# Flagged rows prepared between the last gathered units, and attention turns ahead of value products

### What does this kernel compute?

```python
# layer 0: messages between connected nodes, weighted by adj
s = x @ msg_w[:, :D].T;  d = x @ msg_w[:, D:].T
messages = gelu(s[:, None, :] + d[None, :, :] + msg_b)
aggregated = einsum('ijd,ij->id', messages, adj)
new_feats = concatenate([x, aggregated], -1) @ upd_w.T + upd_b
h = gelu(new_feats) + x
out0 = layernorm(h) * ln_w + ln_b
# layers 1 and 2: five Chebyshev terms of adj @ x; one hop and a gated cell
# layer 3: masked attention with 4 heads of 32
attn = einsum('nhc,mhc->hnm', q, k) / sqrt(32)
alpha = softmax(where(adj == 0, -inf, attn))
out = einsum('hnm,mhc->hnc', alpha, v)      # then a gate between out and x @ Ws + bs
x = layernorm(x + out3)
```

### What does the change do?

The first layer: positions of the last tile's spill are computed one unit earlier, its pick and the flag prefix stand ahead of a step's sums, and flags are spread right behind them. The adj rows of the flagged nodes are loaded from GpSimd's queue between the two units of the last tile; ScalarE's rounding, VectorE's split, the picked messages and half of the erasing are put between the last adds. The one-hots of the rows are made on VectorE from the row numbers (which now count from 1) where TensorE turned them before. The products of the update weights with x are put between the dense scatters, and buffers of the loop move to other slots. In attention the turns stand ahead of the value products, which come one step earlier and wait by thirds for the copies.

```diff
-         (1, 1, 0, 1, 0, 0), (1, 0, 1, 0, 0, 1), (2,), (2,), (2,), (2,))
+         (1, 1, 0, 1, 0, 0), (1, 0, 1, 0, 0, 1), (2,), (2,), (1, 1), (2,))
...
-        adj_raw, sel_hot, pick_hot = slot(4), as_rows(slot(5)), as_rows(slot(6))
-        dense_msgs = [slot(7), slot(4)]
+        adj_raw, sel_hot, pick_hot = slot(4), as_rows(slot(4)), as_rows(slot(6))
+        dense_msgs = [slot(6), slot(8)]
...
# GpSimd
+            def load_rows(b):
+                hold(gp, s_picki, b + 1)
+                gp.indirect_dma_start(out=adj_raw, out_offset=None, in_=adj,
+                                      in_offset=bass.IndirectOffsetOnAxis(ap=rows_i[:, 0:1], axis=0)).then_inc(s_asel, 16)
...
                 for u in range(FIRST[n], FIRST[n + 1]):
+                    if u == FIRST[LAST_JOB] + 1:
+                        load_rows(0)
...
             def dense_batch(b):
-                hold(gp, s_picki, b + 1)
-                gp.indirect_dma_start(out=adj_raw, out_offset=None, in_=adj,
...
                 for k in range(2):
+                    if k == 1:
+                        hold(gp, s_erased, NQ)
+                        hold(gp, s_ut, 1)
...
# TensorE
                 for u in fed_in(step):
                     n = JOB_OF[u]
+                    if step == LAST_JOB and u == FED[step + 1] - 1:
+                        spill_positions(LAST_JOB)
...
                 hold(pe, s_dsum, b * RB + steps * STEP)
-                pe.transpose(psum[:, 2, 0:PT], agg_sel, eye).then_inc(s_dtr, 1)
+                pe.transpose(psum[:, 3, 0:PT], agg_sel, eye).then_inc(s_dtr, 1)
                 for q in range(NQ):
-                    for j in range(TPQ):
-                        ins = pe.transpose(psum[:, 4 + q, PT * j:PT * j + PT], pick_hot[:, TPQ * q + j, :], eye)
-                    ins.then_inc(s_dtr, 1)
...
+                    pe.matmul(psum[:, 4 + q, :], uT[:, 0:PT], xT[:, BANK * q:BANK * q + BANK], start=True, stop=True,
+                              skip_group_check=True)
+                    if q == 0:
+                        hold(pe, s_dcp, b + 1)
+                        scatter_dense(0)
+                    elif q == 1:
+                        scatter_dense(1)
+                    elif q == 2:
+                        scatter_dense(2)
+                        scatter_dense(3)
...
-                if n < STEPS:
-                    sum_units(n)
-                if 1 <= n <= NJ and JOBS[n - 1][0] == TILE:
-                    pick_spilled(n - 1)
-                if n == NJ - 1:
+                if n - 1 == LAST_JOB:
+                    pick_spilled(LAST_JOB)
                     flag_prefix()
                 if n == NJ:
                     pick_nodes(0)
+                if n < STEPS:
+                    sum_units(n)
+                if 1 <= n <= NJ and JOBS[n - 1][0] == TILE and n - 1 != LAST_JOB:
+                    pick_spilled(n - 1)
+                if n - 1 == LAST_JOB:
+                    flag_rows()
+                if n == NJ:
+                    pick_s(0)
                 if n == NJ + 1:
-                    flag_rows()
-            pick_s(0)
+                    turn_update_weights()
...
             def values(t, part):
-                if part == 0:
-                    pe.wait_ge(s_etA, 3 * H * (t + 1))
-                    pe.wait_ge(s_etV, H * (t + 1))
-                    if t >= 1:
-                        pe.wait_ge(s_o, t)
+                last = H * t + H - 1
+                pe.wait_ge(s_etA, 3 * last + min(part + 2, 3))
+                if part == 0 and t >= 1:
+                    pe.wait_ge(s_o, t)
+                if part == 2:
+                    pe.wait_ge(s_etV, last + 1)
...
-                ended, part = divmod(i - LAG - H, H)
-                if part < 3 and ended >= 0:
-                    values(ended, part)
+                ended, part = divmod(i - LAG - H + 1, H)
+                if part == 3 and ended >= 0:
+                    turn_values(ended)
                 if LAG <= i < steps + LAG:
                     turn_probs(i - LAG)
-                if part == 2 and ended >= 0:
-                    turn_values(ended)
+                if part < 3 and 0 <= ended < NT:
+                    values(ended, part)
...
# VectorE
+            def split_rows(b):
+
                 hold(ve, s_ahi, b + 1)
                 ve.tensor_tensor(adj_parts[RB:PT, :], adj_raw[RB:PT, :], adj_parts[RB:PT, :].bitcast(fp32),
                                  ALU.subtract).then_inc(s_alo, 1)
+                ve.tensor_scalar(rows_minus, batch_start[:, 0:NB:PT // RB], -1.0, rows_f, ALU.mult, ALU.add).then_inc(s_minus, 1)
+                hold(ve, s_minus, b + 1)
+                hold(ve, s_alo, b + 1)
+                ve.tensor_tensor(sel_hot, rows_minus.rearrange("p (t o) -> p t o", o=1).to_broadcast([PT, NT, PT]),
+                                 iota_1.rearrange("p (o r) -> p o r", o=1).to_broadcast([PT, NT, PT]), ALU.is_equal).then_inc(s_shot, 1)
...
             make_pick_hot(0)
-            for step in range(NJ, STEPS):
-                feeder(step)()
...
+            feeder(NJ)()
+            take_rows(0)
+            ve.wait_ge(s_aggc, SPLIT_JOB + 1)
+            ve.wait_ge(s_sadd, spill_count(len(GROUPS) - 1))
+            erase_flagged((0, 1))
+            feed = feeder(NJ + 1)
+            feed()
+            take_messages(0)
+            feed()
+            split_rows(0)
+            feeder(NJ + 2)()
+            add_spilled(SPILL_JOBS[-1])
             ve.wait_ge(s_sadd, spill_count(len(GROUPS)))
-            erase_flagged()
+            erase_flagged((2, 3))
...
# ScalarE
+                    if u == FIRST[LAST_JOB] + 1:
+                        high_rows(0)
```

More of the change, by code:

```diff
@@ L33 @@
 SPLIT_JOB = JOBS.index((SPLIT, 0))
+LAST_JOB = TILE_JOBS[-1]
 LAST_TILE = JOBS[TILE_JOBS[-1]][1]
@@ L187, in graph_network @@
         place = ctx.enter_context(ExitStack())
-        place.enter_context(nc.sbuf_tensor("before_selectors", [PT, 1024], fp32))
+        place.enter_context(nc.sbuf_tensor("before_adj_parts", [PT, N], fp32))
+        adj_parts = place.enter_context(nc.sbuf_tensor("adj_parts", [PT, N], fp32r))
+        place.enter_context(nc.sbuf_tensor("before_selectors", [PT, N + 768], fp32))
         selector = place.enter_context(nc.sbuf_tensor("selector", [PT, 2, PT], fp32r))
-        place.enter_context(nc.sbuf_tensor("after_selectors", [PT, N - 1024 - 2 * PT], fp32))
-        adj_parts = place.enter_context(nc.sbuf_tensor("adj_parts", [PT, N], fp32r))
         place.close()
@@ L246, in graph_network @@
         gath = slot(8).rearrange("p (r k d) -> p r k d", r=RING, k=UNIT)
[L247 to L250, removed]
+        twin, row_sum = slot(7)[:, 0:RB + 2], slot(7)[:, 72:72 + STEP]
+        rows_minus, rows_f = slot(7)[:, 80:80 + NT], slot(7)[:, 96:97]
+        sT_sel, agg_selr, agg_sel = [slot(7)[:, PT * k:PT * k + PT] for k in (1, 4, 5)]
+        updw_in, uT = picks[:, 16:16 + 2 * PT], slot(7)[:, 1664:1920]
+        lnw_rows, lnb_rows = slot(7)[:, 1408:1536], slot(7)[:, 1536:1664]
         newT, h_rows, x_again, x1_rows = slot(1), as_rows(slot(2)), as_rows(slot(5)), as_rows(slot(6))
@@ L299, in graph_network @@
         s_sel, s_bc, s_mg, s_red = sem("selector_made"), sem("adj_row_broadcast"), sem("dense_row_gelu"), sem("dense_row_reduced")
-        s_dsum, s_dtr, s_dcA, s_dcp, s_dout, s_dacc = sem("dense_sum"), sem("dense_turned"), sem("dense_turned_by_scalar"), sem("dense_turned_copied"), sem("dense_scattered"), sem("dense_accumulated")
+        s_dsum, s_dtr, s_dcp, s_dout, s_dacc = sem("dense_sum"), sem("dense_turned"), sem("dense_turned_copied"), sem("dense_scattered"), sem("dense_accumulated")
         s_dense, s_iota, s_hc, s_held = sem("dense_done"), sem("iota_moved"), sem("h_copied"), sem("waits_held")
+        s_lnw, s_minus, s_shot = sem("norm_weights"), sem("rows_in_tile"), sem("rows_one_hot")
         s_w2, s_xb, s_utp, s_ut = sem("update_weights"), sem("x_with_bias"), sem("upd_w_turned"), sem("upd_w_copied")
@@ L404, in _ @@
                 load_adj(m)
-            sp.wait_ge(s_aggc, NJ)
+            sp.wait_ge(s_diag, FIRST[SPLIT_JOB + 1])
+            sp.wait_ge(s_picked, sum(k <= SPLIT_JOB for k in TILE_JOBS))
             sp.dma_start(updw_in, upd_w).then_inc(s_w2, 16)
             sp.dma_start(updb_col, column_of(upd_b)).then_inc(s_w2, 16)
-            sp.dma_start(lnw_rows, ln_w.partition_broadcast(PT)).then_inc(s_w2, 16)
-            sp.dma_start(lnb_rows, ln_b.partition_broadcast(PT)).then_inc(s_w2, 16)
+            sp.wait_ge(s_scat, spill_count(len(GROUPS)))
+            sp.dma_start(lnw_rows, ln_w.partition_broadcast(PT)).then_inc(s_lnw, 16)
+            sp.dma_start(lnb_rows, ln_b.partition_broadcast(PT)).then_inc(s_lnw, 16)
             sp.wait_ge(s_dense, 2)
             sp.dma_start(x_again, all_rows(x)).then_inc(s_xa, 16)
+            sp.wait_ge(s_ut, 1)
             sp.dma_start(theta_in, theta.rearrange("k i o -> i k o")).then_inc(s_th, 16)
@@ L480, in _ @@
```

(96 more changed lines are left out.)

### Where does the old version spend its time?

The page is one execution under the profiler, slowest core; times in us unless marked ns, Lnnn a source line. Parts: engine busy times, 40 slices in busy tenths (PEclk is TensorE's granted clock), DMA queues, the critical chain, the costliest instruction groups (busy, mean ns, idle before and its releaser), DMA issues.

```text
span 1025.1 us, 15612 instructions
## 1 busy us (share of the span) xinstructions
PE 853.4 (83%) x5510; PEld 586.6 (57%) x5511; DVE 623.5 (61%) x2313; ACT 528.8 (52%) x940; POOL 233.0 (23%) x302
## 2 busy tenths in 40 slices
PE   6557676755856759999999998999899999999995
PEld 5456665644756425445445444444577777777774
DVE  6989799879933582111011013244878888888885
ACT  4877777756722371000000002323598888888885
POOL 1777767777771020000000000003000000000000
PEclk9665676555657789999999998999999999999998
DMA  5444343633222024322342320001550101010101
GB/s 183 131 134 133 94 129 92 134 91 89 52 50 59 18 56 164 124 86 99 123 123 75 110 82 0 24 0 42 125 123 22 42 23 42 23 43 23 42 3 43
DMA packets 32816, 78.12 MB, mean 76 GB/s; under 512 B 7392, under 2 KB 15072, under 8 KB 30304
## 3 DMA queue, kind: packets, MB, share of 16 engines
q1 hardware_dynamic: 25680, 61.88, 19.5%
q0 software_dynamic: 7056, 15.22, 6.5%
HBM read 61.35 MB, written 10.49 MB: 70 GB/s over the span
## 4 chain that ended last, share of the span: by engine, by line
PE 58%; DVE 19%; ACT 8%; issue 8%; POOL 4%; DMA 2%; SPq 0%; DVEq 0%; ACTq 0%; POOLq 0%
PE psum L832 20%; PE psum L1014 7%; PE psum L848 6%; POOL pool_high L506 4%; PE psum L1025 4%; PE psum L656 4%; PE psum L1000 3%; DVE masked_scores L1555 3%; DVE pool_low L1179 2%; DVE pool_low L1154 2%; PE psum L604 2%; ACT masked_scores L1907 2%; PE psum L798 2%; ACT diag L1708 1%; DVE pool_low L1148 1%
## 5 line engine op out<-in xcount | busy, mean ns | idle before, releaser
L506 POOL DMA_INDIRECT pool_high<-d_rows_dram,column x216 | 211.4, 979 | 94.2 <-issue 61.3
L832 PE MATMUL psum<-adjT,pool_low 128*128 128x512 f32 x384 | 166.3, 592 | 0.0
L1014 PE MATMUL psum<-ident,masked_scores 128*128 128x128 f32 x1024 | 133.3, 278 | 10.4 <-ACT pool_high L1903 5.8
L656 PE MATMUL psum<-diag,pool_high 128*128 128x128 f32 x324 | 76.2, 416 | 74.3 <-ACT pool_high L1712 60.0
L1907 ACT ACTIVATE masked_scores<-masked_scores,pool_high 128x2048 f32<-128x2048 f32 x64 | 129.0, 2015 | 16.0 <-DVE pool_high L1555 16.0
L1014 PEld LDWEIGHTS psum<-ident,masked_scores 128*128 128x128 f32 x1024 | 111.0, 140 | 31.5 <-ACT pool_high L1903 8.5
L832 PEld LDWEIGHTS psum<-adjT,pool_low 128*128 128x128 f32 x384 | 72.3, 190 | 87.5 <-issue 87.5
L656 PEld LDWEIGHTS psum<-diag,pool_high 128*128 128x128 f32 x324 | 67.1, 309 | 82.7 <-ACT pool_high L1712 45.0
L1440 DVE SCALAR_TENSOR_TENSOR pool_low<-psum,pool_low 128x512 f32<-128x512 f32 x12 | 8.3, 691 | 157.2 <-PE psum L832 157.2
L1769 ACT ACTIVATE pool_low<-psum 128x512 f32<-128x512 f32 x20 | 11.7, 593 | 175.7 <-PE psum L791 175.7
L1000 PE MATMUL psum<-k_stack,q_stack 128*128 128x512 f32 x256 | 82.9, 427 | 8.6 <-DVE pool_high L1555 7.6
(11 more groups left out here) (309 smaller groups left out, 1524.9 us busy)
## 6 DMA issues: line engine op xcount, KB each, us to landing
pool_high<-in_adj_dram SPq DMA_DIRECT2D x16, 1024.0 KB, 5.2
pool_high<-in_adj_dram SPq DMA_DIRECT2D x32, 512.0 KB, 5.0
penalties_in<-penalties_dram SPq DMA_DIRECT2D x16, 512.0 KB, 3.2
penalties_dram<-penalties_low SPq DMA_DIRECT2D x16, 256.0 KB, 2.3
penalties_dram<-penalties_high SPq DMA_DIRECT2D x16, 256.0 KB, 4.8
pool_high<-d_rows_dram,column POOLq DMA_INDIRECT x216
k_stack<-qk_parts SPq DMA_DIRECT2D x8, 256.0 KB, 5.0
q_stack<-q_high SPq DMA_DIRECT2D x8, 192.0 KB, 4.4
```

Source lines behind the costliest of these rows:

```text
L506: gp.indirect_dma_start(out=gath[:, u % RING, j, :], out_offset=None, in_=d_rows, in_offset=bass.IndirectOffsetOnAxis(ap=column_for(n)[:, ...
L656: ins = pe.matmul(psum[:, 2 + n % 2, 0:PT], rows, scale, start=first, stop=last, skip_group_check=True)
L832: ins = pe.matmul(psum[:, 4 + n % 2, :], term_rows[k - 1][:, m, :], adjT[:, m, BANK * q:BANK * q + BANK], start=m == 0, stop=m == NT - 1)
L1014: ins = pe.transpose(psum[:, 4 + n % 3, PT * j:PT * j + PT], masked[:, i % MASKS, PT * m:PT * m + PT], eye)
```

### How fast was the old version?

| | before |
|---|---|
| median of 3 runs | 1027.67 us |
| profiled execution: time, span | 1026.82 us, 1025.1 us |
| TensorE busy | 853.4 us (83%) |
| VectorE busy | 623.5 us (61%) |
| ScalarE busy | 528.8 us (52%) |
| GpSimd busy | 233.0 us (23%) |
| mean granted TensorE clock | 0.866 |

### What was predicted before the run?

The prediction saw engines waiting for one another at a half-speed or mixed clock in the seam, and three nearly full engines in attention. It summed 1027.7 - 12.5 (seam) - 11 (attention) = 1004 us, range 991 to 1018.

### Faster or slower?

Run time went down by 1.1%.

The changed kernel takes 1015.61 us (median of 4 runs, 1014.32 to 1017.59) against 1027.24 us before on the same chip: a ratio of 0.9893, 95% interval 0.9875 to 0.9911, so 11.6 us less. The profiled execution took 1015.62 us with a span of 1013.8 us; the mean granted TensorE clock is 0.866, as before.

The account below looks back on a forecast made before the run.

Parts of the forecast that it names:

- First dense multiply near 326, 9.5 us gained: Seam of gathered and dense rows: some 9 us after the last gather's adds, the first dense multiply comes 9.5 us earlier.
- The four dense rows cost the same: First layer, behind the first dense multiply: the four dense rows were to take no more or less time than before.
- 301 was said: Seam: record, prefix and picks come earlier, so the picked rows were put near 301 us, against 310.67 before.
- its end was put near 315: Seam: the last gather was let end near 315 us, about 6 us later than before.
- VectorE's wide work would slow the issues: Seam: VectorE's wide operations slow GpSimd's gather issues, part of the reason for a last gather about 6 us later.
- Another 3 us behind the dense rows: Behind the dense rows: 3.41 us of one-hot turns go, 3.70 us of update products merely fill waits; 3 us gained.
- Attention, 0.7 us of each of 16 tiles, 11 us: Attention loop: turns ahead of products start the copies 1.2 us earlier; 0.7 us a tile taken as gained, 11 us.
- about 1 us a tile in which TensorE is idle: Attention loop: from TensorE's 65.86 busy of 70 us, 16.4 us a tile, at most about 1 us idle.
- The tile of 17.45 us: Attention loop: time of one tile, taken as 832.67 - 815.22 us from one pair of profile lines.
- The forecast of 1004 us: Whole kernel: 1027.7 us less 12.5 for the seam and 11 for attention; faster by over 0.3% at 0.91.
- 12.5 us: First layer's seam in all: 9.5 us up to the first dense multiply and another 3 us behind the dense rows.

### Why was the prediction right in direction and wrong in size?

- **The cause of the gain.** The work on flagged rows left the path between the last gathered unit and the first dense multiply: spreading the flags, the picked messages, rounding and splitting adj rows, 12.05 us of the chain before. The last adds to the first dense multiply took 10.0 us instead of 22.7, and the multiply began 10.0 us earlier. With this part alone the kernel took 1017.51 us (ratio 0.9913 to before); with attention's order alone 1026.35 us (0.9999). That the first part makes the gain is shown by these two runs; how it divides among the four pieces is read from the chains, except for the split, which was moved by itself.
- **First dense multiply near 326, 9.5 us gained: right**, at 325.57, and 9.6 us counted from a gather issue ahead of the changed stretch. The four dense rows cost the same, as said (9.88 us from the first multiply to the turn of the sums in both kernels). The picked rows came at 297.33 where 301 was said; the last gather's rows landed at 315.15, where its end was put near 315, though its issue ended only 2.6 us later than before, not 6. That VectorE's wide work would slow the issues was right too: issues beside it took 1.99 to 2.51 us against 0.94. With split and one-hots put behind the last adds, the last add came 2.5 us earlier after the picks, and the multiply only 0.7 us later. So that piece of the filling cost, in delayed gathers, most of what it saved, and the gain came from the rest. The Trainium skill (GPSIMD Engine Reference, section 1, Specifications) says that GpSimd's SBUF interfaces are shared with VectorE, with contention when a VectorE instruction has two SBUF inputs; the traces agree: a selector copy of GpSimd took 2.21 us beside the two-input split, and 0.30 us in the changed kernel, away from it.
- **Another 3 us behind the dense rows: wrong.** Two steps failed. The prediction took the 3.41 us of turns of the one-hots as plain gain and let the update products merely fill waits. But put between the scatters these products stood on the chain for 4.30 us, and the wait that they had filled, for VectorE's last additions, came to light: the stretch from the turn of the dense sums to the first product with the aggregate took 10.55 us instead of 11.87, 1.3 us gained. And the norm behind it, which the prediction left out, took 19.13 us instead of 17.35: GpSimd's additions to x, whose load is released only by the last dense addition, came 9.4 us earlier than before and the norm's statistics 11.2 us, so that three of the norm's four-element instructions ran beside the additions and took 1.15, 1.03 and 1.22 us (0.61, 0.64 and 0.17 before). No wait for x itself stands on the chain. With x loaded 9 us earlier (released at the end of GpSimd's loop) the same three took 0.17, 0.16 and 0.17 us and the norm 17.43. The first hop of the next layer lost another 0.8 us at a lower granted clock (0.84 against 0.90). In all, where 3 us were to be gained, 1.2 us were lost.
- **Attention, 0.7 us of each of 16 tiles, 11 us: wrong, and the main miss.** It measured 0.19 us a tile, and 1.4 us in all. The prediction saw about 1 us a tile in which TensorE is idle, and took 0.7 us of it as won by turning first. But TensorE's busy time in 70 us rose only from 65.86 to 66.83 us, so of 1.0 us a tile 0.8 us stayed idle (an estimate from these shares and the tiles of 17.21 and 17.02 us). Starting the copies earlier was counted as a gain, though VectorE's next wait lay right behind: its 31.7 us of waiting for turns became 4.8 us, and 26.8 us of waiting for scores came in. The tile of 17.45 us, read from one pair of lines, was too long too (the mean of 13 is 17.21), but the idle share of a tile comes out the same from either, so that isn't what failed.
- **What stays open.** Two rings that were thought to hold the tile at 17.02 us fell. With VectorE's mixing of a finished tile two steps later the tile took 17.31 us, and with the first third of the value products put a step behind the copies that it had waited for, 17.38 us (kernel 1022.91 and 1021.33 us). Same instructions, other places, a longer tile: so the loop's order matters, and the chain passes through three engines in each spacing. Which link must be shortened to get below 17.02 us isn't known. The two parts alone gave 8.5 and -0.3 us, together 11.6; the intervals, some 2 us either way, don't tell whether they help each other.
- **The sum.** The forecast of 1004 us was 11.6 us too low: some 23.5 us were to go and 11.6 went. In the two traces, whose spans lie 11.3 us apart, the first layer's part gave 9.6 us less the 1.2 lost behind the dense rows, 8.4 of its 12.5 us, which agrees with the 8.5 us of that part alone. Attention gave 1.4 of its 11 us. The other 1.5 us are luck: 0.4 us were there ahead of the changed stretch, and 1.1 us came in an untouched stage that took 15.67 instead of 16.80 us at a granted clock of 0.97 against 0.93.

### What carries over to other kernels?

Look for work that needs only early data but stands behind the last arrival, and move it ahead; then check what it slows there, because a wide two-input VectorE instruction can delay GpSimd's DMA issues by most of what it saves (here the last add came 2.5 us later for 3.2 us saved behind it). In a loop over three nearly full engines, size a step by the mean of many rounds, and ask of each wait that goes which wait comes next: here 31.7 us became 4.8 + 26.8. Work that fills a wait is not free to move: the wait stays behind. When a stage ends earlier, look at the loads that its end releases.

### What was not expected of the hardware?

A VectorE instruction on four elements a partition took 1.15 us instead of 0.17 while GpSimd ran additions of 128x512. Not every instruction is slowed there: a reciprocal of the same size took 0.17 us and a 128x512 addition 0.68 us in the same stretch, as elsewhere, and what sets them apart isn't known from these runs. And an indirect DMA issue on GpSimd (0.94 us alone) took up to 3.02 us in the kernel before, and 2.51 us in the changed one, beside a 128x2048 comparison of two SBUF inputs, while the issue beside the erasing multiplies, which read PSUM and one SBUF input, took 0.94 us.
